# Graph attention with a layer norm: the first 1024 items in three parts of the entities, item scores by superblock

## The chip, the cores and the metric

One core of a Trainium2 chip. The time is that of one execution on the device in microseconds; before has a median of 1149.83 over three runs (1148.49 to 1157.67).

## The reference

```python
Wh, We = x @ W, ent @ W                      # x, ent 8192x64, W 64x64
scores = (Wh @ a1)[:, None] + (We @ a2)[None, :]
e = where(scores > 0, scores, 0.2 * scores)
e = where(adj > 0, e, -9e15)                 # adj 8192x8192 int32, 0 or 1
h = softmax(e, axis=1) @ ent + x
x = x + elu(h)
return (x - mean(x)) / sqrt(var(x) + 1e-5)   # over the 64 features
```

Row i of the scores belongs to item i, column j to entity j. About one mark in 1024 is set; a row without any takes the plain mean of the entities.

## The kernel before

**Tiling.** The 8192 items are 8 superblocks of 1024 (8 rows on each of 128 partitions), the 8192 entities 4 chunks of 2048. A superblock's marks in one chunk are one load target `marks` of 4 MB in bf16 (the DMA from POOL casts from int32); there are three slots. A unit is one superblock with two chunks, one half of the entities: 16 units of 32 tiles, a tile being 128 entities by 1024 items. A period is the time of one unit.

**What is computed.** The score is w of the item plus v of the entity. VectorE turns the marks into 1 where there is none and next to 0 where there is one (`clean`, `clean_row`), then finds for each item the greatest v among its marked entities in one pass over the row (`maximum`, 24 passes per unit, 16 of them over half a row; `row_max` at the start). `guard` makes of it a shift per item and scales a diagonal matrix with it (`shift_diag`). For a tile ScalarE writes max(0.8 v + 0.8 w, 0) to PSUM (`relu`, one of two banks) or, for 6 of the 32 tiles, VectorE does it (`write`, to `dve_ps`; tiles `BY_DVE`). TensorE adds the marks times the shift (`turn_marks`, 32 matmuls), ScalarE takes the exponential into a ring of 8 (`exp`), and TensorE multiplies by the entities (`weighted`) and by ones (`counted`), paced by `pieces_by`. It leaves out what is not marked, as its exponential is next to 0.

**Order.** All engines run lists written out by hand. In period u VectorE prepares unit u+1: chunk a, then chunk b, each in a left and a right half of columns, then `guard`. POOL loads half a chunk once TensorE has used the same half of the chunk three before. In the next unit the sums go through ScalarE's `copy_sums` and VectorE's `clear_den`, TensorE turns them in steps 5 to 8 (`turn`), and VectorE reads them: `read_first` for the first half; for the second `join`, which weighs both halves, and `add_first`. `elu_and_mean`, `variance` and `normalise` follow in the period after. So periods alternate: one joins, the other does the rest of the epilogue.

**The start.** v comes from the entities (L437 to L457), then w of all items from one load of x of 2 MB (`w_of_items`, L459), which is turned and kept in DRAM, and SP spreads 1024 of it over the partitions for each superblock (`load_w8`). The two chunks of unit 0 are loaded by row pairs; ScalarE cleans six of the 16 rows (`BY_ACT`). Unit 0 starts behind `guard(0)`, which needs both chunks. The mean of the entities is added on VectorE where an item has no mark (`e_flag`, L590, L591, L607, L609).

**SP's queue**, superblock s: wait for the epilogue of s-1 to let `x_now` go, load it, spread the scores of s+1, wait for the result, store it.

Of the kernel before, what the change touches and what calls it, by code (L numbers as in the profile page):

```python
# [5 lines left out]
def gat_resnorm_kernel(  # L6
# [16 lines left out]

    fp32 = mybir.dt.float32
# [5 lines left out]
    P = 128  # L30
# [7 lines left out]
    H = 2  # L38
    NU = NS * H
    NT = M // P  # L40
    UT = NT // H
    QC = 2048
    NC = M // QC
    UC = NC // H
    CT = QC // P
    HC = QC // 2
# [3 lines left out]
    LIFT = 2.0 ** 40  # L50
    UNIT = 2.0 ** -43
# [3 lines left out]
    PV = UT + UT // 2  # L55
# [6 lines left out]
    def by_act(t):  # L62
        return t not in BY_DVE

    ND = len(BY_DVE)
    NA = UT - ND

    def nth_of_act(u, t):
        return u * NA + sum(by_act(k) for k in range(t))

    def act_tile(n):
        u, k = divmod(n, NA)
        return u * UT + [t for t in range(UT) if by_act(t)][k]

    def pieces_by(step):

        last = UT + 2
        loads = [UT / (UT + 1) if m in TURN_AT else 2.0 for m in range(HOLD, last)]
        done = sum(loads[0:max(0, step - HOLD)]) / sum(loads)
        return int(PV * done + 0.5) if step < last else PV  # L80

    def last_pieces_by(step):

        if step <= HOLD:
            return 0
        return min((step - 1) // 2 * 3 + (step - 1) % 2, int(1.85 * (step - HOLD))) if step < UT + 1 else PV
# [7 lines left out]
    with ctx:  # L94
# [15 lines left out]
        w8_rows = sb("w8_rows", [N // P, P], fp32)  # L110
# [3 lines left out]
        x_now = sb("x_now", [P, NB, F], fp32)  # L114
        y_a = sb("y_a", [P, NB, F], fp32)
# [3 lines left out]
        den_both = sb("den_both", [P, H, NB], fp32)  # L119
        weight = sb("weight", [P, H, NB], fp32)  # L120
        wd = sb("wd", [P, H, NB], fp32)
        wr = sb("wr", [P, H, NB, 1], fp32)
        e_low = sb("e_low", [P, 1, NB], fp32)
        e_diff = sb("e_diff", [P, H, NB], fp32)
        ident_f = sb("ident_f", [P, P], fp32)
        ident_b = sb("ident_b", [P, P], bf16)
        per_g = sb("per_g", [P, H], fp32)
# [12 lines left out]
        e_keep = sb("e_keep", [P, 2 * H, NB, 1], fp32)  # L140
# [6 lines left out]
        e_flag = sb("e_flag", [P, NB, 1], fp32)  # L147
# [4 lines left out]
        x_prod = probs[:, 0:RING // 2, :].rearrange("p a n -> p (a n)").rearrange("p (n f) -> p n f", f=F)  # L152
        x_all = probs[:, RING // 2:RING, :].rearrange("p a n -> p (a n)").rearrange("p (n f) -> p n f", f=F)
# [6 lines left out]
        wa = early[:, 512:512 + 2 * F].rearrange("p (c o f) -> p c o f", c=2, o=1)  # L160
# [16 lines left out]
        x_all_loaded = sem("x_all_loaded")  # L177
# [16 lines left out]
        w8_turned = sem("w8_turned")  # L194
        w8_rows_ready = sem("w8_rows_ready")
# [16 lines left out]
        epi_step = sem("epi_step")  # L212
        elu_exp = sem("elu_exp")
# [3 lines left out]
        PRO_DVE = 6  # L217
        NGUARD = 7
        NEPI, EPI_W, EPI_Y, EPI_LOW, EPI_X, EPI_VAR = 23, 7, 8, 14, 16, 22
# [3 lines left out]
        BY_ACT = 5, 7, 9, 11, 13, 15  # L223
# [22 lines left out]
        def _(sp):  # L246
# [6 lines left out]
            sp.dma_start(x_all, x_rows).then_inc(x_all_loaded, 16)  # L253

            def load_w8(s):

                rows = w8_kept_rows[s * NB:(s + 1) * NB, :].rearrange("(o b) p -> o (b p)", o=1)
                sp.dma_start(w8_bcast[:, s % 2, :], rows.broadcast_to([P, SB])).then_inc(w8_ready[s % 2], 16)

            sp.wait_ge(w8_rows_ready, 2)  # L260
            sp.dma_start(w8_kept_rows, w8_rows[:, :]).then_inc(w8_kept, 16)
            sp.wait_ge(w8_kept, 16)
            for s in range(2):
                load_w8(s)

            for s in range(NS):
                if s:
                    sp.wait_ge(epi_step, (s - 1) * NEPI + EPI_X)
                sp.dma_start(x_now[:, :, :], x_rows[:, s * NB:(s + 1) * NB, :]).then_inc(x_loaded, 16)
                if 2 <= s + 1 < NS:  # L270
                    sp.wait_ge(exp_done, s * H * UT)
                    load_w8(s + 1)
                sp.wait_ge(epi_step, (s + 1) * NEPI)
                sp.dma_start(out_rows[:, s * NB:(s + 1) * NB, :], y_b[:, :, :]).then_inc(out_stored, 16)
# [3 lines left out]
        def _(pool):  # L278
# [5 lines left out]
            def load_columns(g, h, half):  # L284
                u, c = divmod(g, UC)
                s, side = divmod(u, H)
                at = (side * UC + c) * QC + h * HC
# [14 lines left out]
            for h in range(H):  # L302
# [19 lines left out]
            pool.wait_ge(pro_pe, 3)  # L322
            pool.wait_ge(pro_dve, PRO_DVE + 1)
            for h in range(2):
                load_columns(2, h, 1)
            for g in range(SLOTS, NU * UC):
                for h in range(2):
# [3 lines left out]
                    if (g - SLOTS) // UC % H and g - SLOTS >= H * UC and (g - SLOTS) % UC == 0 and h:  # L331
                        root((g - SLOTS) // UC // H - 1)
# [549 lines left out]
```

## Time and profile before

| | |
|---|---|
| Profiled execution | 1149.66 us, span 1147.9, mean granted TensorE clock 0.969 |
| TensorE, weight loads | 988.1 us (86%), 492.9 us (43%) |
| VectorE | 1026.9 us (89%) |
| ScalarE | 1025.3 us (89%) |
| GpSimd | 128.8 us (11%) |
| Marks, POOL's queue | 134.23 MB, 67.6% of 16 DMA engines |
| ScalarE's longest total wait | 47.4 us, exponentials for TensorE's marks |
| VectorE's waits | 32.0 us for loads of marks, 23.0 us for exponentials |

Busy shares are of the span. A row of the timeline has start, duration, engine, line, operation, output and input, count, and in brackets the idle time ahead of it with what ended it. Neighbouring instructions of a pipeline overlap by about 0.1 us.

### The profile page before, as it was taken

The page shows a single profiled execution, that of the slowest core. Times are in us where ns is not written, and L with a number is a line of the kernel's source. Part 1 is how long each engine was busy: PE and PEld are TensorE (multiplying, and loading weights), DVE is VectorE, ACT ScalarE, POOL GpSimd, SP SyncE. Part 2 cuts the span into 40 slices and gives each one's busy share as a digit, 9 for nine tenths or more (in the row PEclk, how much of TensorE's full clock was granted, in tenths as well). Part 3 has the DMA queues.
Part 4 walks back from the last instruction along what each step waited for, and adds up shares of the span by engine and source line. Part 5 has one row for each costly group of instructions (what it writes and reads, how often), then busy time and mean ns, then how long its engine had stood idle before and what let it go on. Part 6 is the DMA issues. An engine that isn't in the chain of part 4 may idle for free.

```text
span 1147.9 us, 49251 instructions
## 1 busy us (share of the span) xinstructions
PE 988.1 (86%) x22888; PEld 492.9 (43%) x22888; DVE 1026.9 (89%) x1503; ACT 1025.3 (89%) x989; POOL 128.8 (11%) x151
## 2 busy tenths in 40 slices
PE   3328989899999989989998999899898989989993
PEld 2113444444444445546444445444454444445441
DVE  7979988999999998999998999999989999999224
ACT  3469999999999999999989999999999999899992
POOL 3001101110111012101110112111011111110000
PEclk8659999999999999999999999999999999999997
DMA  9996788668786788678678778877697677873000
GB/s 217 223 188 103 130 147 141 113 121 148 136 166 116 142 140 162 112 144 142 116 154 149 127 125 158 151 120 133 122 184 129 117 130 140 158 123 65 3 21 10
DMA packets 77917, 150.01 MB, mean 131 GB/s; under 512 B 10960, under 2 KB 11024, under 8 KB 77584
## 3 DMA queue, kind: packets, MB, share of 16 engines
q0 software_dynamic: 65536, 134.23, 67.6%
q1 hardware_dynamic: 12176, 12.63, 3.6%
q8 instruction: 179, 2.93, 1.0%
q14 instruction: 26, 0.21, 0.1%
HBM read 278.94 MB, written 2.13 MB: 245 GB/s over the span
## 4 chain that ended last, share of the span: by engine, by line
PE 38%; DVE 23%; issue 16%; DMA 11%; ACT 10%; POOL 1%; SPq 0%; POOLq 0%; ACTq 0%; DVEq 0%
PE h_ps L802 18%; DVE junk L484 11%; DMA marks<-in_adj_dram 10%; PE den_ps L814 10%; PE act_ps L787 8%; ACT probs L385 7%; DVE dve_ps L562 4%; DVE marks L475 3%; PE dve_ps L787 2%; ACT act_ps L375 2%; DMA ent_sb<-n_L_gnn_entity_embs_dram 1%; PE dve_ps L834 0%; POOL marks L280 0%; DVE y_a L611 0%; DVE y_a L606 0%
## 5 line engine op out<-in xcount | busy, mean ns | idle before, releaser
L484 DVE CUSTOM_DVE_ANT_0 junk<-v_bcast,marks 128x2048 bf16<-128x2048 bf16 (+1 forms) x376 | 585.6, 1606 | 2.1
L802 PE MATMUL h_ps<-probs,ent_sb 128*32 128x512 f32 x4096 | 530.4, 594 | 4.2 <-issue 4.1
L385 ACT ACTIVATE probs<-act_ps,v2k_col 128x1024 f32<-128x1024 f32 x416 | 458.1, 1101 | 48.0 <-PE act_ps L787 47.4
L375 ACT ACTIVATE act_ps<-w_bcast,v_col 128x1024 f32<-128x1024 f32 x416 | 465.0, 1118 | 10.5
L787 PEld LDWEIGHTS act_ps<-shift_diag,marks 128*32 128x32 bf16 x13312 | 241.3, 97 | 318.4 <-issue 165.6
L787 PE MATMUL act_ps<-shift_diag,marks 128*32 128x128 bf16 x13312 | 286.3, 221 | 99.0 <-ACT act_ps L375 47.7
L814 PE MATMUL den_ps<-probs,ones_f 128*32 128x512 f32 x2048 | 281.9, 592 | 1.7 <-issue 1.4
L289 POOL DMA_DIRECT2D marks<-in_adj_dram x120 | 102.8, 861 | 894.8 <-PE act_ps L787 847.9
L802 PEld LDWEIGHTS h_ps<-probs,ent_sb 128*32 128x32 f32 x4096 | 130.8, 110 | 139.1 <-issue 117.0
L475 DVE TENSOR_SCALAR marks<-marks 128x2048 bf16<-128x2048 bf16 x240 | 157.3, 707 | 32.1 <-DMA marks<-in_adj_dram 32.0
L562 DVE TENSOR_SCALAR dve_ps<-w_bcast,nv_col,vk_col 128x1024 f32<-128x1024 f32 x96 | 129.0, 1344 | 24.7 <-ACT probs L388 23.0
L814 PEld LDWEIGHTS den_ps<-probs,ones_f 128*32 128x32 f32 x2048 | 68.4, 110 | 78.7 <-issue 69.3
L388 ACT ACTIVATE probs<-dve_ps 128x1024 f32<-128x1024 f32 x96 | 97.3, 1014 | 2.4 <-PE dve_ps L787 2.4
L787 PE MATMUL dve_ps<-shift_diag,marks 128*32 128x128 bf16 x3072 | 65.3, 220 | 16.8 <-DVE dve_ps L562 12.1
L787 PEld LDWEIGHTS dve_ps<-shift_diag,marks 128*32 128x32 bf16 x3072 | 50.9, 97 | 21.6 <-DVE dve_ps L562 15.5
L834 PEld LDWEIGHTS dve_ps<-ident_f,hsum 128*128 128x128 f32 x128 | 19.0, 188 | 52.2 <-issue 50.3
L343 ACT ACTIVATE marks<-marks 128x2048 bf16<-128x2048 bf16 x6 | 11.5, 1910 | 23.1 <-DMA marks<-in_adj_dram 23.1
L834 PE MATMUL dve_ps<-ident_f,hsum 128*128 128x128 f32 x128 | 31.1, 325 | 1.0 <-DVE dve_ps L573 1.0
L484 DVE DVE_READ_ACCUMULATOR2_ANT vmax_part<- 128x1 f32 x376 | 30.8, 82 | 0.0
L312 POOL TENSOR_TENSOR e_rstd<-e_a,minus_half 128x8 f32<-128x8 f32 x8 | 18.2, 2274 | 110.7 <-DVE e_a L632 110.6
L568 DVE COPY den_sb<-den_ps 128x512 f32<-128x512 f32 x16 | 11.0, 685 | 18.1 <-PE den_ps L814 18.1
L528 DVE TENSOR_TENSOR shift_diag<-ident_b,e_round 128x1024 bf16<-128x1024 bf16 x16 | 19.5, 1218 | 0.0
(99 smaller groups left out, 265.6 us busy)
## 6 DMA issues: line engine op xcount, KB each, us to landing
marks<-in_adj_dram POOLq DMA_DIRECT2D x128, 1024.0 KB, 13.5
w_bcast<-w_kept_rows SPq DMA_DIRECT2D x8, 512.0 KB, 11.2
ent_sb<-n_L_gnn_entity_embs_dram SPq DMA_DIRECT2D x4, 512.0 KB, 6.9
probs<-in_x_dram SPq DMA_DIRECT2D x1, 2048.0 KB, 11.0
x_now<-in_x_dram SPq DMA_DIRECT2D x8, 256.0 KB, 9.2
out_dram<-y_b SPq DMA_DIRECT2D x8, 256.0 KB, 7.5
marks<-in_L_gnn_a_dram SPq DMA_DIRECT2D x2, 0.2 KB, 2.3
w_kept_rows<-w_rows SPq DMA_DIRECT2D x1, 32.0 KB, 6.0
```

The lines of the kernel that those rows point to most:

```text
L289: pool.dma_start(marks[slot(g)][:, half * HN:(half + 1) * HN, h * HC:(h + 1) * HC], adj_rows[:, rows:rows + HN, at:at + HC])\
L375: nc.scalar.activation(act_ps[n % 2][:, :], w8_bcast[:, s % 2, :], ACT.Relu, bias=v8_col[:, j:j + 1]).then_inc(act_written, 1)
L385: nc.scalar.activation(probs[:, t % RING, :], act_ps[nth_of_act(u, t) % 2][:, :], ACT.Exp, bias=v2k_col[:, j:j + 1]).then_inc(exp_done, 1)
L388: nc.scalar.activation(probs[:, t % RING, :], dve_ps[:, :], ACT.Exp).then_inc(exp_done, 1)
L475: nc.vector.tensor_scalar(piece, piece, 0.0, NEAR, ALU.is_le, ALU.add).then_inc(cleaned, 1)
L484: nc.vector.tensor_tensor_reduce(out=junk[:, n % 2, 0:width], in0=v_bcast[:, first:first + width], in1=marks[slot(g)][:, b, at:at + width] ...
L528: nc.vector.tensor_tensor(shift_diag[:, u % 2, :, :], ident_b[:, :].rearrange("p (o n) -> p o n", o=1).broadcast_to([P, NB, P]), e_round[: ...
L562: nc.vector.tensor_scalar(dve_ps[:, :], w8_bcast[:, s % 2, :], nv8_col[:, j:j + 1], vk_col[:, j:j + 1], ALU.max, ALU.add).then_inc(dve_wri ...
L787: mm = nc.tensor.matmul(bank[k * G:(k + 1) * G, b * P:(b + 1) * P], marks[slot(g)][:, b, at:at + G], shift_diag[:, u % 2, b, :], start=Fal ...
L802: mm = nc.tensor.matmul(h_ps[h * F + k * G:h * F + (k + 1) * G, :], ent_sb[:, j, k * G:(k + 1) * G], probs[:, t % RING, h * HB:(h + 1) * H ...
L814: mm = nc.tensor.matmul(den_ps[at:at + G, :], ones_f[:, 0:G], probs[:, (2 * pair + i) % RING, h * HB:(h + 1) * HB], start=(pair == 0), sto ...
L834: nc.tensor.matmul(dve_ps[:, b * P:(b + 1) * P], hsum[:, b * P:(b + 1) * P], ident_f[:, :], start=(b == 0), stop=True, skip_group_check=True)
```

## The change

Chunks now stand in a list of units: the first two units have one chunk each (16 tiles, none written by VectorE), the other 15 two. Superblock 0 has three parts, the others two; there are 17 units. Unit 0 starts when chunk 0 is reduced. In the periods of the short units the sums of the unit before are read behind the last passes of chunk a (`read_part`, after `clear_den`, with the part kept in `y_c` in superblock 0), and the join of superblock 0 has one term more.

The scores of superblock 0 come from its own 256 KB of x, are turned by eight matmuls and copied by ScalarE. Those of s+1 come in the last period of s behind `variance` (`w_of`), from `x_next`, and SP writes them to DRAM element by element (`spread_w8`), then spreads them. SP's order is changed. `BY_ACT` is 3, 5, 7. POOL loads all of chunk 2 behind the mean. The mean of the entities, times 2^-90, is put into the turned sums by a matmul of one row (`turn`), and the sum of weights starts at 2^-90, which replaces the flag.

```diff
+    UC = 2
+    UNITS = [range(0, 1), range(1, 2)] + [range(g, g + UC) for g in range(UC, NS * NC, UC)]
+    TINY = 2.0 ** -90
-        loads = [UT / (UT + 1) if m in TURN_AT else 2.0 for m in range(HOLD, last)]
+            loads = [0.97 if m in TURN_AT else 2.0 for m in range(HOLD, last)]
+            return int(pieces(u) * done + 0.5) if step < last else pieces(u)
...
-            sp.dma_start(x_all, x_rows).then_inc(x_all_loaded, 16)
+            sp.dma_start(x_now[:, :, :], x_rows[:, 0:NB, :]).then_inc(x_loaded, 16)
+            def spread_w8(s):
+                rows = w8_kept_rows[s * NB:(s + 1) * NB, :]
+                sp.wait_ge(w8_ready_col, s)
+                sp.dma_start(rows.rearrange("b p -> p b"), w8_col[:, s * NB:(s + 1) * NB],
+                             allow_slow_non_contiguous=True).then_inc(w8_kept, 16)
+                sp.wait_ge(w8_kept, 16 * s)
+                if s >= 2:
+                    sp.wait_ge(exp_done, (s - 1) * NT)
+                sp.dma_start(w8_bcast[:, s % 2, :], rows.rearrange("(o b) p -> o (b p)", o=1).broadcast_to([P, SB]))\
+                    .then_inc(w8_ready[s % 2], 16)
...
+            sp.wait_ge(adj_loaded[0][HN - 1], 16)
+            load_next(1)
             for s in range(NS):
                 if s:
                     sp.wait_ge(epi_step, (s - 1) * NEPI + EPI_X)
+                    sp.dma_start(x_now[:, :, :], x_rows[:, s * NB:(s + 1) * NB, :]).then_inc(x_loaded, 16)
+                if s + 1 < NS:
+                    spread_w8(s + 1)
+                if s + 2 < NS:
+                    load_next(s + 2)
+                if s:
+                    store(s - 1)
+            store(NS - 1)
...
-            pool.wait_ge(v_step, 2 * NC)
+            pool.wait_ge(pro_pe, 3)
+            pool.wait_ge(pro_dve, MEAN)
             for h in range(2):
-                load_columns(2, h, 0)
+                for half in range(2):
+                    load_columns(2, h, half)
...
+            def w_of(s):
+                dve.wait_ge(x_next_loaded, 16 * s)
+                chained(nc.vector.tensor_tensor(x_next[:, :, :], x_next[:, :, :], wa[:, 0, :, :].broadcast_to([P, NB, F]),
+                                                ALU.mult), w_step, 2 * s - 1)
+                chained(nc.vector.tensor_reduce(w_col[:, s * NB:(s + 1) * NB], x_next[:, :, :], AX.X, ALU.add), w_step, 2 * s)
+                nc.vector.tensor_scalar(w8_col[:, s * NB:(s + 1) * NB], w_col[:, s * NB:(s + 1) * NB], 1.0 - ALPHA, None,
+                                        ALU.mult).then_inc(w8_ready_col, 1)
...
-                chained(nc.vector.tensor_scalar(e_flag[:, :, :], e_a[:, :, :], 0.0, None, ALU.is_equal), epi_step, n + 4)
-                chained(nc.vector.tensor_tensor(e_b[:, :, :], e_a[:, :, :], e_flag[:, :, :], ALU.add), epi_step, n + 5)
...
-                chained(nc.vector.tensor_tensor(y_b[:, :, :], mean_ent[:, :, :].broadcast_to([P, NB, F]),
-                                                rows_of(e_flag[:, :, :]), ALU.mult), epi_step, n + 11)
-                chained(nc.vector.tensor_tensor(y_a[:, :, :], y_a[:, :, :], y_b[:, :, :], ALU.add), epi_step, n + 12)
+                if parts(s) == KMAX:
+                    chained(nc.vector.tensor_tensor(y_c[:, :, :], y_c[:, :, :], rows_of(wr[:, 1, :, :]), ALU.mult),
+                            third_step, 2)
+                    chained(nc.vector.tensor_tensor(y_a[:, :, :], y_a[:, :, :], y_c[:, :, :], ALU.add), third_step, 3)
...
             def period(u):
...
+                wrote = len(by_dve(u)) > 0
...
-                if u:
+                if wrote:
                     clear_den(u - 1)
                 if s and side == 1:
                     elu_and_mean(s - 1)
...
                     maxes_of_rows(a, third)
-                if u and side == 1:
-                    read_first(s)
-                elif u:
+                if not wrote:
+                    clear_den(u - 1)
+                    maxes_of_rows(a, fourth)
+                if is_last(u - 1):
                     join(s - 1)
-                write(u, 1)
+                else:
+                    read_part(u - 1)
+                if wrote:
+                    write(u, 1)
...
                 if s and side == 1:
                     variance(s - 1)
-                if more:
+                if is_last(u) and s + 1 < NS:
+                    w_of(s + 1)
+                if more and wrote:
                     maxes_of_rows(a, fourth)
...
-            w_of_items()
+            w_of_first()
...
+                if n == NB - 1:
+                    guard(0)
+            guard(1)
+            for u in range(1, NU):
                 period(u)
...
                     pe.wait_ge(cleared, u + 1)
+                    nc.tensor.matmul(dve_ps[:, 0:HB], ones_f[0:1, :], mean_ent[0:1, :, :].broadcast_to([1, NB, F]),
+                                     start=True, stop=True, skip_group_check=True)
```

## Rows read from the trace of the kernel before

**Rows 1.** Busy time per engine in one unit; costliest group of `dve_ps` exponentials.

```profile
core 0: us, PE busy (x) PEld busy (x) DVE busy (x) ACT busy (x) POOL busy (x), PEclk, DMA share, GB/s
533.00:597.00 64.00, 58.51 (x1368) 29.02 (x1363) 63.06 (x94) 60.53 (x58) 8.05 (x9) 1.00 0.83 150
...
L388 ACT ACTIVATE probs<-dve_ps 128x1024 f32<-128x1024 f32 x96 | 97.3, 1014 | 2.4 <-PE dve_ps L787 2.4
```

**Rows 2.** Timeline of VectorE at the start: item scores, last pass, first shift.

```profile
20.36 4.43 DVE L461 TENSOR_TENSOR probs<-probs,marks 128x4096 f32<-128x4096 f32 x1
...
29.27 0.20 DVE L696 TENSOR_SCALAR w_col<-w_col 128x64 f32<-128x64 f32 x1
...
71.07 2.29 DVE L484 CUSTOM_DVE_ANT_0 junk<-v_bcast,marks 128x2048 bf16<-128x2048 bf16 x1
...
74.83 1.22 DVE L528 TENSOR_TENSOR shift_diag<-ident_b,e_round 128x1024 bf16<-128x1024 bf16 x1
```

**Rows 3.** ScalarE's cleanings of the fourth and eighth pair; the load of x.

```profile
41.07 1.91 ACT L343 ACTIVATE marks<-marks 128x2048 bf16<-128x2048 bf16 x1 [1.42 <-DMA marks<-in_adj_dram]
...
65.27 1.91 ACT L343 ACTIVATE marks<-marks 128x2048 bf16<-128x2048 bf16 x1 [1.04 <-DMA marks<-in_adj_dram]
...
probs<-in_x_dram SPq DMA_DIRECT2D x1, 2048.0 KB, 11.0
```

**Rows 4.** Timeline of ScalarE's exponentials, and VectorE's read of turned sums.

```profile
77.29 1.12 ACT L385 ACTIVATE probs<-act_ps,v2k_col 128x1024 f32<-128x1024 f32 x1 [6.04 <-PE act_ps L787]
...
90.43 1.10 ACT L385 ACTIVATE probs<-act_ps,v2k_col 128x1024 f32<-128x1024 f32 x1
...
94.80 1.10 ACT L385 ACTIVATE probs<-act_ps,v2k_col 128x1024 f32<-128x1024 f32 x1
...
143.58 1.10 ACT L385 ACTIVATE probs<-act_ps,v2k_col 128x1024 f32<-128x1024 f32 x1
...
160.31 1.10 ACT L385 ACTIVATE probs<-act_ps,v2k_col 128x1024 f32<-128x1024 f32 x1
...
162.49 0.17 DVE L578 COPY den_both<-dve_ps 128x8 f32<-128x8 f32 x1 [0.88 <-PE dve_ps L836]
...
1064.12 1.11 ACT L385 ACTIVATE probs<-act_ps,v2k_col 128x1024 f32<-128x1024 f32 x1
```

**Rows 5.** Timeline of VectorE: two periods of the middle, one wait elsewhere.

```profile
446.74 1.29 DVE L475 TENSOR_SCALAR marks<-marks 128x2048 bf16<-128x2048 bf16 x2 [3.78 <-DMA marks<-in_adj_dram]
...
532.85 1.22 DVE L528 TENSOR_TENSOR shift_diag<-ident_b,e_round 128x1024 bf16<-128x1024 bf16 x1
...
576.50 1.29 DVE L475 TENSOR_SCALAR marks<-marks 128x2048 bf16<-128x2048 bf16 x2 [0.21 <-DMA marks<-in_adj_dram]
...
596.83 1.22 DVE L528 TENSOR_TENSOR shift_diag<-ident_b,e_round 128x1024 bf16<-128x1024 bf16 x1
597.96 1.34 DVE L562 TENSOR_SCALAR dve_ps<-w_bcast,nv_col,vk_col 128x1024 f32<-128x1024 f32 x1
...
635.74 2.49 DVE L475 TENSOR_SCALAR marks<-marks 128x2048 bf16<-128x2048 bf16 x4
...
643.98 1.28 DVE L475 TENSOR_SCALAR marks<-marks 128x2048 bf16<-128x2048 bf16 x2
...
664.30 1.22 DVE L528 TENSOR_TENSOR shift_diag<-ident_b,e_round 128x1024 bf16<-128x1024 bf16 x1
```

**Rows 6.** Timeline of the DMA issues of POOL and SP in that period.

```profile
566.61 1.55 POOL L289 DMA_DIRECT2D marks<-in_adj_dram  x2 [15.59 <-PE act_ps L787]
...
575.92 0.43 SPq L258 DMA_DIRECT2D w_bcast<-w_kept_rows  x1
```

**Rows 7.** Group of a VectorE product of 512 elements: busy, mean ns.

```profile
L607 DVE TENSOR_TENSOR y_b<-mean_ent,e_flag 128x512 f32<-128x512 f32 x8 | 5.5, 692 | 0.3
```

**Rows 8.** Mean's products, a step with a turn, SP's DMA packets.

```profile
L764 PE MATMUL h_ps<-ent_sb,marks 128*128 128x512 f32 x16 | 8.6, 697 | 0.0
...
350.71 0.63 PE L787 MATMUL act_ps<-shift_diag,marks 128*32 128x128 bf16 x32 [0.16 <-ACT act_ps L375]
...
q1 hardware_dynamic: 12176, 12.63, 3.6%
```

More of the change, by code:

```diff
@@ L54, in gat_resnorm_kernel @@
     RING = 8
-    PV = UT + UT // 2
     LOW = -3.0e38
@@ L60, in gat_resnorm_kernel, with first_tile, tiles, sb_of @@
     COPY_AT = 2
[L62 to L77, printed above, removed]
-        loads = [UT / (UT + 1) if m in TURN_AT else 2.0 for m in range(HOLD, last)]
-        done = sum(loads[0:max(0, step - HOLD)]) / sum(loads)
-        return int(PV * done + 0.5) if step < last else PV
-    def last_pieces_by(step):
+    def first_tile(u):
+        return UNITS[u][0] * CT
+    def tiles(u):
+        return len(UNITS[u]) * CT
+    def sb_of(u):
+        return UNITS[u][0] // NC
+    def part_of(u):
+        return u if u < KMAX else (u - KMAX) % 2
+    def parts(s):
+        return 2 if s else KMAX
+    def is_last(u):
+        return part_of(u) == parts(sb_of(u)) - 1
+    def last_unit(s):
+        return KMAX - 1 + 2 * s
+    def unit_of(g):
+        return g if g < UC else g // UC + 1
+    def pieces(u):
+        return tiles(u) * 3 // 2
+    def by_dve(u):
+        return BY_DVE if len(UNITS[u]) == UC else ()
+    DVE_TILES = [first_tile(u) + t for u in range(NU) for t in by_dve(u)]
+    ACT_TILES = [n for n in range(NG * CT) if n not in DVE_TILES]
+    def pieces_by(u, step):
+        last = tiles(u) + 2
+        if u + 1 < NU:
+            loads = [0.97 if m in TURN_AT else 2.0 for m in range(HOLD, last)]
+            done = sum(loads[0:max(0, step - HOLD)]) / sum(loads)
+            return int(pieces(u) * done + 0.5) if step < last else pieces(u)
         if step <= HOLD:
             return 0
-        return min((step - 1) // 2 * 3 + (step - 1) % 2, int(1.85 * (step - HOLD))) if step < UT + 1 else PV
+        return min((step - 1) // 2 * 3 + (step - 1) % 2, int(1.85 * (step - HOLD))) if step < last - 1 else pieces(u)
     x_rows = x.rearrange("(p n) f -> p n f", p=P)
@@ L396, in period @@
+                for t in range(tiles(u)):
+                    n = first_tile(u) + t
+                    if n in ACT_TILES and ACT_TILES.index(n) + 1 < len(ACT_TILES):
+                        relu(ACT_TILES.index(n) + 1)
+                    exp(n)
                     if u and t == COPY_AT:
                         copy_sums(u - 1)
-                    if s and side == 0:
+                    if s and part_of(u) == 0:
                         if t == WEIGHT_AT:
@@ L815, in counted @@
                                               probs[:, (2 * pair + i) % RING, h * HB:(h + 1) * HB],
[L816 removed]
+                                              start=(pair == 0), stop=(pair == tiles(u) // 2 - 1), skip_group_check=True)
                 mm.then_inc(pv_done, 1)
             def products(u, step):
[L821 to L822 removed]
+                for n in range(pieces_by(u, step), pieces_by(u, step + 1)):
                     if n % 3 < 2:
@@ L855, in _ @@
                 period(u)
-            products(NU - 1, UT)
+            products(NU - 1, tiles(NU - 1))
             for b in range(HN):
```

337 lines of the change are left out of this document (167 added, 170 removed).

## The prediction

> **What bounds the kernel now.** I read the busy time of one unit in the middle first, then the timeline of ScalarE and VectorE unit by unit, then who waits for a DMA. Before is 1149.66 us in the profiled execution (span 1147.9), against a median of 1149.83, so the sum below is made against 1149.66 and needs no shift. No engine is free: in one unit of 64 us VectorE, ScalarE and TensorE work 63.1, 60.5 and 58.5 [rows 1]. The reader should see three stretches.
>
> The start: the first shift, which lets TensorE mark the first tile, ends at 76.05 (74.83 + 1.22) [rows 2]. Until then VectorE cleans and reduces the rows of two chunks as the DMA brings them: the fourth pair of rows is there at 41.07, the eighth at 65.27, 6.05 us a pair [rows 3].
>
> The middle: the exponential of a unit's first tile starts at 143.58 for the second unit and at 1064.12 for the last, 14 units, 65.75 us each [rows 4]. A tile that ScalarE writes costs it 2.185 us (90.43 to 94.80 is two), one that VectorE writes 1.01 [rows 1]; 26 and 6 of them and a copy of about 0.4 make 63.3. VectorE is as full: between two shifts 532.85 and 596.83 it works 64 us with 0.2 us of waiting [rows 5]. In that stretch lies a third loop: half a chunk can be loaded only when TensorE is through with it. It is issued at 566.61 and cleaned at 576.50, 9.9 us later [rows 5, 6]; from there 20.3 us of VectorE's work lead to the next shift. So three limits lie within about 2 us of each other, and a saving on one pays only until the next ends it.
>
> The end: the last unit's tail, a chain of small VectorE operations.
>
> **The first shift.** The scores of all items cost VectorE 20.36 to 29.47 [rows 2]. In their place stand a multiply and a reduction of 512 elements, taken at 0.69 each from a product of that size [rows 7], and a small one, 0.17 as the small copy at 162.49 [rows 4]: VectorE is free at 22.0. Then it needs only chunk 0: eight passes of 2.29 [rows 2], six cleanings at 0.62 (2.49 for four) [rows 5], the mean with its factor 0.9, guard and shift 2.7 (73.36 to 76.05) [rows 2]: 47.6 if nothing waits. The load of x shrinks from 2048 KB, landing after 11.0 us [rows 3], to 256 KB; part of it ran beside the loads ahead of the marks, so I give the marks 5 us of it: the fourth pair comes at 36 and the first of chunk 1 at 42 to 43, also behind the new load of the next items. I add 1.6 of waiting: 49.2. Bounds: 47.6, and 53 if the smaller load frees nothing.
>
> **The two short units.** All 32 tiles are ScalarE's, and VectorE has no tile to write. First exponential at 49.2 + 1.24 (76.05 to 77.29) = 50.4. 24 tiles at 2.185 are 52.4; the copy 0.4; TensorE starts slowly, and 77.29 to 90.43 was 13.1 where five tiles and one of VectorE's want 11.9 [rows 1, 4], so 1.2 more: 104.4 for the ninth tile of unit 1. VectorE prepares units 1 and 2 meanwhile: chunks 1 and 2 at 18.3 + 5.0 each and a guard of 2.7 bring it from 49.2 to its read of unit 0's sums at about 98, and it waits there, since the last turn comes 2.18 after that exponential (160.31, 162.49) [rows 4]: 106.6. Read 0.9. Behind it stand the passes of chunk 3: 635.74 to 664.30 is 28.6, less three writes of 1.34 that such a unit holds, 24.5 [rows 5]. Shift of unit 2 starts at 132.0, ends 133.2, first exponential 134.5; TensorE has idled some 9 us and is slow again, 1.2: 135.7 against 143.58. **Gain 7.9.** Most of the 27 us by which the main loop starts earlier is eaten by VectorE, whose passes for chunks 2 and 3 are not fewer.
>
> **VectorE in the middle.** Per 1024 items, two products of 0.69 and two small operations go (1.9 with gaps) from the unit that joins; a multiply, a reduction and a small one come (1.65) to the other unit. In the joining unit (596.83 to 664.30) the second chunk's right half is cleaned at 643.98, 47.2 after the shift, without a wait; 1.9 earlier it would nearly meet the transfer. I take 1.3 of gain in seven units (bounds 0 and 1.9): -9.1. In the other the same place comes 43.6 after the shift and waits for the DMA, 0.21 to 3.78 in six such units, mean 1.9 [rows 5]. The 1.65 of new work lies ahead of it and could hide. But SP now sends, just before these loads, what it sent at 575.92 and later than them [rows 6]: the spread of the scores (512 KB) and the next items (256 KB). At 6.05 us a MB that is 4.5 us of DMA, partly in the gap ahead of the load. I take 1.4 of loss in six units (bounds 0 and 3.5): +8.4. Together **-0.7**.
>
> **TensorE.** The mean becomes one more product of 512 columns per unit: 1.07 (8.6 for eight) [rows 8], 17 times. In a step with a turn it waits only 0.16 us for ScalarE [rows 8], but it works a tile ahead, so ScalarE can stay fed and the lag is made up later. I take 0; bounds 0 and 1.07 in each of 15 units, 16 in all.
>
> **The new DMA of the scores.** It writes 1024 single elements of 4 bytes. SP's packets took 3.6% of 16 engines over 1147.9 us for 12176, 54 ns each [rows 8]: 3.5 us on every engine, 7 times, in a stretch where the loads of the first half have landed. Taken as 0 beyond the above; were a packet twice the mean, 7 us, and the rival (c) follows. The Trainium skill (DMA: Bandwidth & Descriptors, Rules for kernel authors) says that a non-contiguous last dimension lowers to one descriptor per element and advises against it. No row of before shows such a transfer; by the mean packet the sum stays, and by a dearer one it is rival (c).
>
> **Waits on queues.** On SP the store of a result stands behind the scores' write and spread; both are done some 6 us before the result is. On POOL chunk 2's first halves now wait for the mean; they are needed at 74, and land before. The third part adds about 1.8 of VectorE to the first join, in a unit where it is ahead. **The tail** loses two products and two small ones (1.9 with gaps) and gains the mean's product (1.07): -0.8.
>
> Sum: 1149.66 - 7.9 - 0.7 - 0.8 = **1140.3**.
>
> **Rivals.** (a) The loads' slack in the other unit suffices, and the joining unit keeps its gain: 1149.7 - 7.9 - 9.1 - 0.8 = 1132. For it: the gap of the DMA ahead of the load. Against: three limits within 2 us. 0.22. (b) The lead of the start is lost to TensorE: the short units put 24 pieces into 15 steps, 1.85 a step for 1.66 before, and the mean's product costs half its price, 0.5, in each of 15 units: 1140.3 + 7.5 + 2 for the short units = 1150. For it: TensorE works 58.5 of 64 us already [rows 1]. Against: it waits for ScalarE in most steps. 0.19. (c) Slower: the single-element write. If an element takes twice the mean packet or more, 7 us on every engine at 28 to 35 us after the shift, it and the spread behind it run into the loads issued at 34; the loads land 3.5 later than in my sum in seven units, +24.5: 1165. It decides once they land over 45.1 after the shift, where VectorE arrives. Against it: the gap. 0.11. The rule of the Trainium skill cited above (DMA: Bandwidth & Descriptors, Rules for kernel authors) speaks for it. (d) That the first shift is not earlier would need chunk 0 to be late; it is within (b).
>
> My forecast has 0.48. A change of 1% is 11.5 us, about what a measurement of this kernel can tell: faster means below 1138.3. (a) and a third of the forecast's own spread (1134 to 1147) lie there: 0.39. Above 1161.3 only (c): 0.08. The range leaves out half of (a)'s lower side and (c): 1129 to 1154.
>
> **What would show it.** First shift ending near 49 and that of unit 2 near 133, with VectorE waiting some 8 us for the turned sums of unit 0; ScalarE idle about 12 us ahead of unit 2. Joining units about 64.5 and the others about 67. Wrong if the wait for the right half grows past 3 us, if ScalarE waits for marks in the middle by several us a unit, or if unit 2's shift comes after 136.

## The result, and the profile after

The changed kernel is slower: median 1188.8 us (1188.5 to 1190.37) against 1153.75 (1148.49 to 1158.17) for the kernel before on the same chip, ratio 1.0308, interval [1.0252, 1.0365]. The forecast was 1140.3, range 1129 to 1154. In the profiled executions it is 1190.37 against 1149.66, +40.7.

The page of after: span, busy time of the engines, then the queue of SP (packets, MB, share of 16 engines).

```profile
span 1188.6 us, 49406 instructions
PE 1024.7 (86%) x22952; PEld 503.8 (42%) x22952; DVE 1016.5 (86%) x1505; ACT 1024.2 (86%) x992; POOL 126.2 (11%) x151
q1 hardware_dynamic: 20096, 11.84, 3.7%
```

No engine's share rose. TensorE is busy 36.6 us longer (988.1 before), of which 19.0 are the mean's products; VectorE and ScalarE, which worked 1026.9 and 1025.3, do no more, but stand idle 51 and 42 us longer. So the loss is in waits. The start is close to the forecast (timelines of VectorE and ScalarE of after; start, duration, engine, line, operation, and in brackets the idle time ahead and what ended it):

```profile
49.24 1.22 DVE L570 TENSOR_TENSOR shift_diag<-ident_b,e_round 128x1024 bf16<-128x1024 bf16 x1
107.64 0.17 DVE L632 COPY den_both<-dve_ps 128x8 f32<-128x8 f32 x1 [8.84 <-PE dve_ps L906]
132.95 1.22 DVE L570 TENSOR_TENSOR shift_diag<-ident_b,e_round 128x1024 bf16<-128x1024 bf16 x1
135.41 1.12 ACT L412 ACTIVATE probs<-act_ps,v2k_col 128x1024 f32<-128x1024 f32 x1 [12.41 <-PE act_ps L855]
270.11 1.22 DVE L570 TENSOR_TENSOR shift_diag<-ident_b,e_round 128x1024 bf16<-128x1024 bf16 x1
345.35 1.22 DVE L570 TENSOR_TENSOR shift_diag<-ident_b,e_round 128x1024 bf16<-128x1024 bf16 x1
410.56 1.22 DVE L570 TENSOR_TENSOR shift_diag<-ident_b,e_round 128x1024 bf16<-128x1024 bf16 x1
1101.34 1.22 DVE L570 TENSOR_TENSOR shift_diag<-ident_b,e_round 128x1024 bf16<-128x1024 bf16 x1
```

The exponential of unit 2 starts at 135.41 where [rows 4] has 143.58. The rows from 270.11 on show the loss: 75.2 us to 345.35, a period that computes and writes scores, and 65.2 from there to 410.56, one that joins. From the shift of unit 2 on there are seven periods of each kind.

| between shifts | before | after | sum |
|---|---|---|---|
| start, to the shift of unit 2 | 138.87 | 132.95 | -5.9 |
| mean of the 7 periods with scores | 66.08 | 72.45 | +44.6 |
| mean of the 7 joining periods | 65.48 | 65.89 | +2.9 |
| last shift to the end | 88.2 | 87.3 | -0.9 |

Inside such a period, first SP's queue (issues), then GpSimd's, then what VectorE and TensorE waited for:

```profile
301.90 0.38 SPq L283 DMA_DIRECT2D w_kept_rows<-w_col  x1
313.67 0.33 SPq L288 DMA_DIRECT2D w_bcast<-w_kept_rows  x1
308.46 1.48 POOL L321 DMA_DIRECT2D marks<-in_adj_dram  x2 [15.26 <-PE act_ps L855]
324.78 1.30 DVE L516 TENSOR_SCALAR marks<-marks 128x2048 bf16<-128x2048 bf16 x2 [7.11 <-DMA marks<-in_adj_dram]
312.43 0.34 PE L855 MATMUL act_ps<-shift_diag,marks 128*32 128x128 bf16 x9 [3.13 <-issue]
321.37 0.71 PE L855 MATMUL act_ps<-shift_diag,marks 128*32 128x128 bf16 x17 [3.23 <-issue]
```

The write of 4 KB starts at 301.90, and the spread that waits for it goes out at 313.67: **11.8 us for 1024 elements** (10 to 13 in the seven). The same stretch by windows (busy us of PE, PEld, DVE, ACT, POOL, granted clock, DMA share, GB/s), and the DMA queues from 300 to 315 (packets, MB, share of 16 engines):

```profile
301.00:306.00 5.00, 4.17 (x100) 1.78 (x92) 4.97 (x5) 4.51 (x5) 0.00 (x0) 1.00 1.02 166
306.00:311.00 5.00, 3.30 (x79) 2.09 (x71) 3.87 (x7) 4.39 (x4) 2.53 (x3) 1.00 0.03 2
311.00:316.00 5.00, 3.57 (x69) 1.71 (x73) 5.00 (x10) 3.04 (x3) 1.16 (x1) 1.00 0.73 52
316.00:321.00 5.00, 2.13 (x63) 1.12 (x55) 1.67 (x2) 2.23 (x2) 0.00 (x0) 1.00 1.01 213
```

```profile
DMA  9999999999999995200000000000000963999225
GB/s 219 213 240 202 186 186 175 164 191 208 213 208 154 123 117 19 17 6 0 0 0 0 0 0 0 0 0 0 0 0 0 33 11 5 38 33 27 5 11 66
q1 hardware_dynamic: 1040, 0.00, 4.0%
```

The DMA engines stand at 3% from 306 to 311 while the write is under way: its 1040 packets (1024 elements, and 16 more) took 4.0% of 16 engines in 15 us, 9 ns each. They are through long before SP goes on. The first two lines below are of the queues from 304 to 307 and from 307 to 311.5, then the loads of marks asked for in the second of these windows and, for comparison, in before from 566 to 577 (issues, KB each, us from issue to landing):

```profile
q1 hardware_dynamic: 1040, 0.00, 20.1%
DMA packets 0, 0.00 MB, mean 0 GB/s; under 512 B 0, under 2 KB 0, under 8 KB 0
marks<-in_adj_dram POOLq DMA_DIRECT2D x2, 1024.0 KB, 19.0
marks<-in_adj_dram POOLq DMA_DIRECT2D x2, 1024.0 KB, 12.8
```

All 1040 packets start before 307; then no packet of any queue starts for 4.5 us, although marks are asked for at 308.46. They land after 19.0 us instead of 12.8, and VectorE waits 7.11 us. TensorE, meanwhile, stops for 3 us twice with nothing that the profile shows to wait for ("issue"). Over the whole run (the view of waits of after: engine, tile and line, what was waited for, us in total, times, the longest) the rows that grew are

```profile
DVE marks L516 <- DMA marks<-in_adj_dram: 62.0, 21, 7.1
PE act_ps L855 <- issue: 19.4, 25, 3.2
PE dve_ps L855 <- issue: 19.4, 14, 4.0
PE h_ps L871 <- issue: 7.5, 7, 1.9
```

where before had 32.0 for VectorE and, in the same view,

```profile
PE act_ps L787 <- issue: 14.6, 20, 2.5
PE dve_ps L787 <- issue: 4.6, 5, 2.2
PE h_ps L802 <- issue: 4.1, 4, 1.4
```

The traces of before and after hold a hint on these stops. Both have a queue q8 of the kind "instruction" with 179 packets of 16 KB, one for every 256 instructions of TensorE (45904 in after). From 306.6 to 319 none of them starts, where the mean distance is 6.6 us; the next starts between 319.1 and 319.2 and takes 0.97 us, and TensorE goes on at 321.37. Of TensorE's stops over 1.35 us in the middle of the run, all 5 in before and 10 of 15 in after end 1.1 to 1.5 us behind the end of such a packet.

### The profile page after: what moved, and what is told of

Same layout as the page of the kernel before. It is cut to its first block, busy times and chain, and to the rows that moved or that the text cites. A ratio compares the mean times of both kernels' runs of the same rounds, so it can differ in the third digit from the quotient of the medians.

```text
span 1188.6 us, 49406 instructions
## 1 busy us (share of the span) xinstructions
PE 1024.7 (86%) x22952; PEld 503.8 (42%) x22952; DVE 1016.5 (86%) x1505; ACT 1024.2 (86%) x992; POOL 126.2 (11%) x151
## 4 chain that ended last, share of the span: by engine, by line
PE 44%; issue 18%; DVE 15%; ACT 13%; DMA 8%; another core or an unknown queue 2%; POOL 0%; SPq 0%; POOLq 0%; ACTq 0%; DVEq 0%
PE h_ps L871 21%; PE den_ps L883 11%; ACT probs L412 9%; PE act_ps L855 9%; DVE junk L526 8%; DMA marks<-in_adj_dram 7%; ACT act_ps L403 3%; PE dve_ps L855 3%; DVE dve_ps L614 2%; DVE marks L516 2%; DMA ent_sb<-n_L_gnn_entity_embs_dram 1%; PE dve_ps L904 0%; DVE shift_diag L570 0%; PE dve_ps L902 0%
## 5 line engine op out<-in xcount | busy, mean ns | idle before, releaser
L412 ACT ACTIVATE probs<-act_ps,v2k_col 128x1024 f32<-128x1024 f32 x422 | 464.7, 1101 | 99.2 <-PE act_ps L855 83.0
L871 PE MATMUL h_ps<-probs,ent_sb 128*32 128x512 f32 x4096 | 542.6, 604 | 7.5 <-issue 7.5
L403 ACT ACTIVATE act_ps<-w_bcast,v_col 128x1024 f32<-128x1024 f32 x422 | 471.7, 1118 | 10.9
L855 PEld LDWEIGHTS act_ps<-shift_diag,marks 128*32 128x32 bf16 x13504 | 244.6, 97 | 313.5 <-issue 167.2
L855 PE MATMUL act_ps<-shift_diag,marks 128*32 128x128 bf16 x13504 | 293.1, 221 | 95.8 <-ACT act_ps L403 43.3
L614 DVE TENSOR_SCALAR dve_ps<-w_bcast,nv_col,vk_col 128x1024 f32<-128x1024 f32 x90 | 120.9, 1343 | 22.7 <-ACT probs L415 21.1
L415 ACT ACTIVATE probs<-dve_ps 128x1024 f32<-128x1024 f32 x90 | 91.2, 1014 | 4.3 <-PE dve_ps L855 4.1
L855 PEld LDWEIGHTS dve_ps<-shift_diag,marks 128*32 128x32 bf16 x2880 | 49.2, 97 | 32.0 <-issue 21.8
L394 ACT ACTIVATE hsum<-h_ps 128x512 f32<-128x512 f32 x17 | 10.2, 597 | 12.8 <-PE den_ps L883 12.3
## 6 DMA issues: line engine op xcount, KB each, us to landing
marks<-in_adj_dram POOLq DMA_DIRECT2D x128, 1024.0 KB, 13.5
```

The lines of the kernel that those rows point to most:

```text
L403: nc.scalar.activation(act_ps[n % 2][:, :], w8_bcast[:, s % 2, :], ACT.Relu, bias=v8_col[:, j:j + 1]).then_inc(act_written, 1)
L412: nc.scalar.activation(probs[:, n % RING, :], act_ps[ACT_TILES.index(n) % 2][:, :], ACT.Exp, bias=v2k_col[:, j:j + 1]).then_inc(exp_done, 1)
L415: nc.scalar.activation(probs[:, n % RING, :], dve_ps[:, :], ACT.Exp).then_inc(exp_done, 1)
L614: nc.vector.tensor_scalar(dve_ps[:, :], w8_bcast[:, s % 2, :], nv8_col[:, j:j + 1], vk_col[:, j:j + 1], ALU.max, ALU.add).then_inc(dve_wri ...
L855: mm = nc.tensor.matmul(bank[k * G:(k + 1) * G, b * P:(b + 1) * P], marks[slot(g)][:, b, at:at + G], shift_diag[:, u % 2, b, :], start=Fal ...
L871: mm = nc.tensor.matmul(h_ps[h * F + k * G:h * F + (k + 1) * G, :], ent_sb[:, j, k * G:(k + 1) * G], probs[:, n % RING, h * HB:(h + 1) * H ...
```

## The experiments

The experiments ran on five chips, one group on each, beside the kernel before; so ratios are compared, and times only within a group. The kernel before took 1138.4, 1137.96, 1156.03, 1136.57 and 1137.59 us on them.

**Chip 1: is it the form of the write?** The changed kernel with its scores turned on VectorE and stored as 32 runs of 128 bytes:

```diff
-                sp.dma_start(rows.rearrange("b p -> p b"), w8_col[:, s * NB:(s + 1) * NB],
-                             allow_slow_non_contiguous=True).then_inc(w8_kept, 16)
+                for k in range(P // G):
+                    sp.dma_start(rows[:, k * G:(k + 1) * G], w8_t[k * G:k * G + NB, :]).then_inc(w8_kept, 16)
...
+                nc.vector.transpose(w8_t[:, :], w8_pad[:, :]).then_inc(w8_ready_col, 1)
```

> The kernel after, with one edit: the 1024 item scores of a superblock are turned on VectorE in 32x32 blocks and written to DRAM as 32 runs of 128 bytes instead of 1024 single elements. Theory A (the single-element write holds up the loads of marks and TensorE's supply of instructions, 6 us in each of seven periods): the periods with the scores fall from 72.5 to about 66, the write takes under 4 us instead of 12, and the time is 1188.8 - 45 = 1144, 4 to 10 us under before. Theory B (the loss comes from the spread of 512 KB and the next items' 256 KB that now run just ahead of the loads of marks, or from VectorE's 1.65 us more): the periods stay at 71 or more and the time over 1180.

1136.4 us, **0.9977 [0.9953, 1.0001]**. Periods 65.96 with scores and 64.74 joining. SP's queue in it (and one window, columns as above):

```profile
294.41 2.38 SPq L287 DMA_DIRECT2D w_kept_rows<-w_t  x4
297.70 0.34 SPq L291 DMA_DIRECT2D w_bcast<-w_kept_rows  x1
294.00:299.00 5.00, 5.00 (x107) 2.72 (x103) 4.97 (x7) 4.97 (x6) 0.23 (x1) 1.00 0.26 46
```

3.3 us from store to spread instead of 11.8 (2.2 to 5.4 in the seven), and TensorE, VectorE and ScalarE are all busy meanwhile. Theory A holds and B fails: the whole loss hangs on this one DMA. The time is 2 us under that of the kernel before and not 4 to 10.

The kernel before, with six such writes added in the periods that have them in the change (to a spare array, nobody reads it):

```diff
+                if s < NS - 2:
+                    sp.wait_ge(epi_step, s * NEPI + EPI_VAR)
+                    sp.dma_start(extra_rows[s * NB:(s + 1) * NB, :].rearrange("b p -> p b"), w8_col[:, s * NB:(s + 1) * NB],
+                                 allow_slow_non_contiguous=True).then_inc(extra, 16)
+                    sp.wait_ge(extra, 16 * (s + 1))
```

> The kernel before, with six extra writes of 1024 single elements (4 KB) to a DRAM tensor nobody reads, one behind the variance of each of the first six superblocks, where the kernel after has its own; SP waits for each. Theory A: each costs 5 to 7 us, 30 to 42 in all, so 1181 to 1192, and in the periods that hold one TensorE stands still without a wait and the right half of chunk b is waited for 5 to 7 us. Theory B: no more than 1 us each, under 1160.

1160.59, **1.0204 [1.0158, 1.025]**: 3.9 us a write by the ratio, with nothing else of the change. That is less than the 5 to 7 of theory A and more than B's 1. The same 4 KB as 128 runs of 32 bytes:

> As the run with the extra writes, the same 4 KB from the same partitions at the same moments, but as 128 runs of 32 bytes. If the price goes by the number of elements (about 11.5 ns each), a write takes some 1.5 us more than its latency and the time stays within 5 us of before, 1150 to 1158. If any small write from SP at this place costs, or the wait on its end does, it is 1181 or more, as with single elements.

1139.14, **1.0011 [0.9983, 1.004]**: nothing that shows. So it is neither the bytes nor the extra DMA with SP's wait for it, but the single elements. What in them costs stays open: their number, their size of 4 bytes, and that neighbours go to the same few bytes of DRAM were always changed together. And three element writes in the last unit, where no marks are loaded any more:

> The kernel before, with three extra writes of 1024 single elements in the last unit, at tiles 15, 20 and 25, when no marks are loaded any more and ScalarE alone sets the pace. If part of the price is TensorE standing without instructions, the unit grows by 2 to 5 us for each, 6 to 15 in all: 1156 to 1165. If the price is only that the loads of marks come late, nothing is added: within 2 us of before.

1148.09, **1.0087 [1.0058, 1.0116]**: 3.3 us each without any load of marks to hold up. SP's queue shows them, and TensorE again stops for "issue":

```profile
1084.18 24.21 SPq L277 DMA_DIRECT2D extra_rows<-w_col  x3
1116.78 0.78 PE L794 MATMUL act_ps<-shift_diag,marks 128*32 128x128 bf16 x20 [3.26 <-issue]
```

So a late load of marks is not needed for a loss, and TensorE's stops are what the trace has in its place. That it stops because its own instructions come by DMA, and late, fits the packets of q8 above; here one of them takes 3.74 us instead of the usual 0.96. No run moved the instructions alone, so it is the best reading and not shown.

**Chip 2: what the rest of the change is worth.** All four start from the kernel of chip 1 with runs. First, the scores of items 1024 and up all computed where VectorE waits 8.8 us in unit 1, with SP's order as before:

> The run with the scores turned on VectorE, and the scores of superblocks 1 to 7 all computed at once in the wait of 8.8 us that VectorE has for unit 0's sums, from 1.75 MB of x loaded behind chunk 2; SP's order in the middle is that of before. Theory A (VectorE's 1.65 us and the earlier spread cost the 0.9 us by which the periods with the scores were longer than before's): those periods return to before's 65.0, the start loses 0 to 2 us, 0.5% under the run with the turned scores, ratio to before 0.990 to 0.994. Theory B (they are longer because of the mean's product on TensorE): no change, 0.996 to 1.0.

1133.69, **0.9952 [0.9928, 0.9977]**; 64.93 with scores and 65.62 joining. So the periods with scores are back at before's 65.0, as theory A had it; but the joining ones are 0.6 to 0.9 longer than in the kernel with runs (65.06 and 64.74), and the ratio stays above A's 0.990 to 0.994. Then SP storing a result ahead of the spread:

```diff
+                if s:
+                    store(s - 1)
                 if s + 1 < NS:
                     spread_w8(s + 1)
...
-                if s:
-                    store(s - 1)
```

> The run with the scores turned on VectorE, but SP stores the result first and only then writes and spreads the next scores and loads the next items. If the 512 KB and 256 KB ahead of the loads of marks cost, the periods with the scores get 0.5 to 1 us shorter, ratio 0.991 to 0.995. If only VectorE's 1.65 us cost, nothing changes, 0.996 to 1.0.

1138.61, **1.0005 [0.9979, 1.0031]**: no gain from SP's order (the kernel with runs had 0.9977 and 1.0). The mean of the entities back on VectorE, the product on TensorE taken out:

> The run with the scores turned on VectorE, but the mean of the entities back on VectorE with its four operations per superblock, and no product of one row on TensorE. By my prediction (1.3 us gained in each joining period, TensorE's product free) the joining periods grow by 1.3 and the time by 9 us, ratio 1.005. If the product costs TensorE what it saves VectorE, the time stays, 0.995 to 1.0; if it costs more, it falls below 0.995.

1141.18, **1.0028 [0.9999, 1.0056]**. The joining periods are 65.18, against 65.37 in the run above: the four operations of VectorE do not lengthen them by the 1.3 of my forecast. The short parts' sums read ahead of the last passes, as in long units:

```diff
-                    maxes_of_rows(a, fourth)
...
-                if more and wrote:
+                if more:
                     maxes_of_rows(a, fourth)
```

> The run with the scores turned on VectorE, but in the two short periods the sums are read ahead of the last two passes of chunk a, as in the long ones. The read waits for TensorE's turn in either order, so the two passes (4.4 us) move behind it: VectorE's wait for unit 0's sums grows from 8.8 to 13 us, unit 2's shift comes 4.4 us later, the time grows by 2 to 4.5 us, ratio 0.999 to 1.002. If the order does not matter, 0.9977 as before.

1141.85, **1.0039 [1.0015, 1.0063]**, the shift of unit 2 at 135.88, 4.2 to 4.5 later than in the two runs above, with VectorE waiting 13.5 instead of 8.7, as expected; the ratio is a little above the 0.999 to 1.002. Next to the run with SP's order changed, both of these are about 3 us slower, in the direction in which the change went, with intervals that overlap.

**Chip 3: size of the write, and a later read.** Six writes of 256 elements in the kernel before, then six times eight writes of 128:

> The kernel before, with six writes of single elements added, each 256 elements (128 partitions x 2) instead of the 1024 of the earlier run, which cost about 3.9 us apiece and 1.0204 in all. If the price goes with the number of elements, each costs about 1 us, so the ratio is about 1.005. If a write of this kind had a fixed price whatever its size, it would be 1.02 again. If other queues can cover the first few us of such a write, it is 1.000 to 1.002.

> The kernel before, with the same six times 1024 single elements, each time as eight instructions of 128 elements one behind the other on the same queue. If the price goes with the elements in all, the ratio is that of the single instruction, about 1.02. If the harm is that one long instruction holds what other queues need until it is through, others get in between the eight, and the ratio is 1.000 to 1.005.

1169.55, **1.012 [1.0071, 1.0168]**, and 1199.64, **1.0341 [1.0292, 1.039]**. By the medians that is 2.3 us for a quarter of the elements and 7.3 for eight eighths of them. Both expectations miss in every branch: the price is not in proportion to the elements, and cutting the write in eight does not let others in. It looks as if each instruction costs something of its own (7.3 / 8 is 0.9 us for 128 elements); but the single write of 1024 was not measured on this chip.

The kernel with runs, and in the short period unit 0's sums read behind all passes and `guard(2)`; TensorE works off unit 1's pieces before it waits for the shift of unit 2:

```diff
+                        if u == 1:
+                            for step in range(t, t + 3):
+                                products(u, step)
                         turn_marks(u + 1, 0)
...
-                else:
+                elif wrote:
                     read_part(u - 1)
...
                     guard(v)
+                    if not wrote:
+                        read_part(u - 1)
```

> The changed kernel with its scores turned on VectorE and stored as runs, as in the first run of this kind (0.9977), and two things more: in the short second unit VectorE reads the first unit's turned sums behind all its passes for the third unit's shift, and TensorE works off the pieces of the second unit that it has held back before it waits for that shift. Theory: the wait of 8 to 9 us between passes goes, the third unit's shift is ready at about 124 instead of 132, ScalarE stands some 4 to 8 us less ahead of it, and the ratio is about 0.990. Rival: ScalarE is through with the second unit only at about 121 and TensorE's backlog and low clock set the pace there, so the shift comes earlier and nothing follows: 0.997.

1135.9, **0.982 [0.9778, 0.9862]**. Together with the scores of chip 2's first kernel:

> The kernel with the other scores computed in VectorE's wait (0.9952) plus the late read of the sums and the earlier working off of TensorE's pieces; the scores move into the next long unit, ahead of its middle piece's right half, where VectorE waited 2.4 and 4.0 us. Theory: both gains add, 0.986 to 0.990. Rival: the two use the same idle time, then it is no better than 0.9952.

1137.03, **0.9845 [0.9777, 0.9913]**: the two do not add. Both beat the kernel before and the changed one. In the first, the shift of unit 2 stands at 123.59 and ScalarE waits 2.83 us ahead of that unit:

```profile
123.59 1.22 DVE L578 TENSOR_TENSOR shift_diag<-ident_b,e_round 128x1024 bf16<-128x1024 bf16 x1
126.29 1.11 ACT L415 ACTIVATE probs<-act_ps,v2k_col 128x1024 f32<-128x1024 f32 x1 [2.83 <-PE act_ps L866]
```

The size of this gain stays open. The kernel before is slow on this chip (1156 against 1137 to 1138 on the others), while the new kernel's 1135.9 is what the one with runs took on two other chips (1136.4, 1137.01). They never shared a chip. The changed kernel suffers less from such a chip than the kernel before: it took 7 us more where that took 1153.75 than where it took 1137 (1188.8 against 1181.8). If the kernel with runs also takes 7 us more here, it would stand at 1144, and the late read would be worth about 0.7% (an estimate).

**Chip 4: is a write dearer in the changed kernel?**

> The changed kernel itself, again, beside the two kernels below on one chip. In its own comparison it took 1.0308 of the kernel before; by the six writes added to the kernel before (1.0204, or 3.9 us each) seven would come to 1.024, and 0.9977 for the change with its scores turned on VectorE would then leave 1.021. If the price of a write goes with the chip, the three ratios agree here among themselves and this one is 0.9977 + 7/6 of what the next kernel shows. If the write costs more in the changed kernel than in the kernel before, for what it delays there (the spread of the scores and the loads behind it), this one stays about 0.010 above that sum.

> The kernel before with six writes of 1024 single elements added, as in the run that gave 1.0204, here on the chip of the changed kernel. Chip theory: the ratio moves with the changed kernel's, 1.027 if that is 1.031. Place theory: 1.020 whatever that one is.

> The changed kernel with its scores turned on VectorE and stored as runs of 128 bytes, which gave 0.9977 on another chip. 0.995 to 1.000 expected; what the changed kernel stands above it is the whole price of its seven writes of single elements.

1181.85, **1.0402 [1.0369, 1.0436]**; 1161.37, **1.0229 [1.0197, 1.0261]**; 1137.01, **1.0 [0.9978, 1.0022]**. By the medians a write costs (1181.85 - 1137.01) / 7 = 6.4 us in the change and (1161.37 - 1136.57) / 6 = 4.1 added to before. So the chip is not the reason.

**Chip 5: its place in the period.** The added write put off by a wait on the exponentials done:

```diff
+                    sp.wait_ge(exp_done, (2 * s + 3) * UT + 13)
```

> The kernel before with the six added writes of 1024 single elements (1.0229 in the last comparison, 4.1 us each) put off from 28.8 us to about 31 us after the shift, the point at which the changed kernel has them; the next load of marks is then asked for about 4 us after the write instead of 6 to 9. Place theory: the load is held 2 us longer and VectorE waits 5 to 6 us for it instead of 3 to 5, so a write costs about 6 us, ratio about 1.03. If the distance to the next load is not what matters: 1.023 again.

> The same six writes put off to about 39 us after the shift, behind the issue of the load at 35 us and ahead of the one at 51. Place theory: no load is asked for while the write runs, only TensorE's missing instructions remain, as in the last unit (3.3 us each there): ratio 1.015 to 1.019. If it is dearer than at 28.8 us, the load that is already on its way is held too.

1178.78, **1.0341 [1.0282, 1.0399]**, 6.9 us a write: 1.3 to 3.9 us later in the period brings it to the price it has in the change. 1176.68, **1.0331 [1.0289, 1.0372]**, 6.5 us (the wait is for 17 there): behind the load it is no cheaper, so my reason, the distance to the next load alone, was too narrow. Its rows, GpSimd's issue, SP's and VectorE's wait:

```profile
435.65 1.53 POOL L297 DMA_DIRECT2D marks<-in_adj_dram  x2 [15.23 <-PE act_ps L795]
439.03 0.37 SPq L278 DMA_DIRECT2D extra_rows<-w_col  x1
456.07 1.29 DVE L483 TENSOR_SCALAR marks<-marks 128x2048 bf16<-128x2048 bf16 x2 [4.01 <-DMA marks<-in_adj_dram]
457.70 0.73 PE L795 MATMUL dve_ps<-shift_diag,marks 128*32 128x128 bf16 x20 [5.11 <-issue]
```

A load that was asked for 3.4 us ahead of the write is cleaned 20.4 us after its issue (9.9 in [rows 5, 6]). So it is held too. Here the engines do not stand still: their share is full, but the rate (last figure) falls from 204 GB/s in the 5 us before to half and less:

```profile
444.00:449.00 5.00, 4.91 (x116) 2.02 (x108) 4.28 (x8) 4.97 (x6) 0.00 (x0) 1.00 1.12 106
449.00:454.00 5.00, 3.59 (x100) 1.63 (x92) 3.06 (x5) 4.56 (x5) 1.53 (x2) 1.00 1.15 93
454.00:459.00 5.00, 1.30 (x24) 0.70 (x28) 2.89 (x3) 0.53 (x1) 0.00 (x0) 0.61 1.00 43
```

28.8 us after the shift would then be the cheap place because the last load has landed and the next is 6 to 9 us off. This fits the three places but was not isolated.

> The changed kernel with six of its seven writes of the scores put off to about 39 us after the shift (the first stays). In its own place a write costs 6.4 us. Place theory: 2 to 3 us less for each of the six, ratio about 1.025 instead of 1.040. If the price is the same at every place: 1.040.

1181.76, **1.0374 [1.0328, 1.0421]**. This run says nothing on the place: the count it waited for lies a period too early and had long been reached, so the writes stayed at 30.3 to 31.0 us after the shift. It repeats the changed kernel.

## Why the prediction was wrong

**The step that failed is "The new DMA of the scores", "Taken as 0".** I took each single element at the mean packet of before, 54 ns [rows 8], so 3.5 us on every engine, and hid that in a gap between loads. Here a packet took 9 ns of an engine, 0.6 us in all on each, and yet the write lasted 11.8 us. Engine time was the wrong measure: for most of the write the engines stand still, or where a load is in flight move it at half its rate, and what other queues had asked for comes late. It costs 6.4 us a write, 45 us for the seven; without it the kernel is at 0.9977 and 1.0.

**Rival (c)** had the culprit and the place, with 3.5 us for each of seven writes by late loads; VectorE did wait 3.8 to 7.1 us for them, past the 3 us that the forecast named as a sign of being wrong. But its condition, 7 us on every engine, was not met either (0.6), so that it came nearest, at 1165, is in part luck. It also missed TensorE's stops, the only loss seen in the last unit, at 3.3 a write. My chance of 0.11 leaned on the "gap", which covers engine time and nothing else. The Trainium skill (DMA: Bandwidth & Descriptors, Rules for kernel authors) says that a non-contiguous last dimension gives one descriptor per element and that the data should be rearranged instead: 1040 packets for 1024 elements agree, and so do the kernels with runs. I had let the rule decide only between two prices of a packet.

**The start** went nearly as forecast: first shift ending at 50.46 (49.2), wait of 8.84 (8), shift of unit 2 at 132.95 (132.0), ScalarE idle 12.4 (12), exponential at 135.41 (135.7). The gain there is 8.2 us (143.58 less 135.41) for the 7.9 of the forecast, on this chip. It is smaller where the kernel before is faster: in the profiles of such kernels with added writes on chips 1, 4 and 5 that exponential stands at 139.5 to 141.1, and in those of the change and its relatives with the same start at 133.7 to 134.8. On chip 1, runs against added runs, it is 134.33 against 139.47, 5.1 earlier. Of that, 3.6 is given back in unit 2 (67.4 us to the next unit's first exponential instead of 63.8). TensorE stood still before it and came back at the lower of its two clocks, half speed, with unit 1's pieces still to do. Windows of the kernel with runs (the granted clock is the third number from the end), then TensorE's rows:

```profile
125.00:130.00 5.00, 0.00 (x0) 0.00 (x0) 5.00 (x5) 0.00 (x0) 0.00 (x0) 0.50 1.11 202
130.00:135.00 5.00, 1.77 (x40) 1.15 (x44) 4.69 (x15) 0.68 (x1) 0.00 (x0) 0.50 0.38 72
133.23 1.04 PE L864 MATMUL act_ps<-shift_diag,marks 128*32 128x128 bf16 x32 [13.65 <-DVE shift_diag L578]
134.04 3.08 PE L880 MATMUL h_ps<-probs,ent_sb 128*32 128x512 f32 x16
```

I had 1.2 us for this. That the low clock and the backlog are all of the 3.6 was not isolated.

**The middle.** Joining periods: forecast -1.3 each; with runs they are 64.74 against 64.84, -0.1 on chip 1, and -0.6 on chip 4. Periods with scores: forecast +1.4; with runs +0.9 on chip 1. So on that chip, with the write mended, the lead of the start is eaten up. In the profiles of chip 1, runs against added runs: -4.0 to the shift of unit 2, +5.9 over the fourteen periods (3.3 of it in the first, unit 2's), -1.4 in the tail, +0.4 in all, against medians of 1136.4 and 1139.14. That saving on one of three limits pays little was argued in the forecast and still priced at -9.1.

**TensorE's product for the mean** was sized right, 19.0 us for 17 (1.07 each forecast), but whether it is free stays open: one run took it out and gave VectorE its four operations back together, and was no faster (1.0028).

```profile
L902 PE MATMUL dve_ps<-mean_ent,ones_f 1*128 1x512 f32 x34 | 19.0, 639 | 1.0 <-DVE dve_ps L625 1.0
```

**The tail** was -0.9 (forecast -0.8).

## What to carry to other kernels

A DMA whose packets are single elements is priced by how long it lasts and by what stands behind it on every queue, not by its bytes or its engines' busy time; the gap in the engines' use did not hide it. Turn the data on an engine first, even for 4 KB: runs of 32 and of 128 bytes cost nothing that showed here. And a gain read off the rows of one profile holds for its chip: the 8.2 us here were 5.1 on chip 1, where the row of before came 4.1 earlier and that of the change 1.1.

## What the runs showed of the hardware that I had not expected

- 4 KB from a tile to DRAM in 1024 elements: 10 to 13 us, during which the DMA engines' share falls to 0.03. In the write shown its packets all start in the first 5 us, and for 4.5 us behind them no queue starts any. The same 4 KB in 128 runs of 32 bytes: 1.0011, no loss.
- Cut into eight instructions it cost 7.3 us, where the single one cost 3.9 to 4.1 on two other chips.
- TensorE stops up to 3 to 5 us for "issue" in and behind such a write, also when no marks are loaded; in before and after 15 of its 20 longest stops in the middle end 1.1 to 1.5 us behind a packet of the instruction queue.
- The kernel before differs by chip, 1136.6 to 1156.0, and the changed kernel's ratio with it: 1.0308 and 1.0402 for 1188.8 and 1181.85 us.
